# Layer 0's butterfly products in attention blocks 2, 5, 6 and 7, with three staging buffers

## The edit

The phases "exp", "down" and "con" move from blocks 4, 5 and 6 to blocks 5, 6 and 7; "up" stays in block 2. Their pieces keep their slots. The staging buffer `fout` has three copies instead of two, so that the copy of piece n waits for the store of piece n - 3 instead of n - 2, and the semaphores that count stores are three. The buffers of the loads, `fmix` and `fwide`, are three as before. VectorE's sum of the bias moves with "exp", to slot 2 of block 6.

```diff
--- before.py
+++ after.py
@@ -243,7 +243,7 @@
 
 
 PHASES = ("up", "exp", "down", "con")
-PHASE_OF = {2: "up", 4: "exp", 5: "down", 6: "con"}
+PHASE_OF = {2: "up", 5: "exp", 6: "down", 7: "con"}
 PHASE_SLOTS = (3, 3, 4, 5, 6, 7, 7, 8, 9, 10, 11, 12, 12, 13, 14, 15)
 MIX_OF = {"up": 0, "exp": 1, "down": 2, "con": 3}
 
@@ -377,7 +377,7 @@
                 wk, wv, wqT = [early.enter_context(nc.sbuf_tensor(f"{pre}_{name}", [P, DC, D], F32)) for name in ("wk", "wv", "wqT")]
             fmix = [sb(f"fmix{i}", [P, P]) for i in range(3)]
             fwide = [sb(f"fwide{i}", [P, D]) for i in range(3)]
-            fout = [sb(f"fout{i}", [P, 2, D]) for i in range(2)]
+            fout = [sb(f"fout{i}", [P, 2, D]) for i in range(3)]
             oT_s = sb("oT_s", [P, 2, FT, BLOCK], F32R)
             fill_at = lambda kind, j: PHASES.index(kind) * FI + j
             w_k, w_v = (lambda c, f: wk[:, c, f * P:(f + 1) * P]), (lambda c, n: wv[:, c, :])
@@ -535,8 +535,8 @@
                     for i in range(2):
                         sp.wait_ge(z[f"mix_kept{i}"], (MIX_OF[kind] + 1) * MIX_QUARTERS // 2 * 16)
                     if kind in ("exp", "con"):
-                        for i in range(2):
-                            sp.wait_ge(z[f"fu_kept{i}"], fill_at(kind, 0) // 2 * 16)
+                        for i in range(3):
+                            sp.wait_ge(z[f"fu_kept{i}"], (fill_at(kind, 0) - i + 2) // 3 * 16)
                     if kind == "exp":
                         sp.wait_ge(z["fu_bias"], 1)
                         sp.dma_start(s["mid_b"].rearrange("(p j) -> p j", j=FI), fbias[0][:, :]).then_inc(z["mid_b_kept"], 16)
@@ -565,8 +565,8 @@
                     to = {"up": lambda: s["mid_up"].rearrange("(p j) d -> p j d", j=FI)[:, j, :],
                           "down": lambda: s["mid_down"].rearrange("(j q) d -> q j d", q=P)[:, j, :],
                           "exp": lambda: s["wexp"][j], "con": lambda: s["wcon"].rearrange("(p j) x d -> p j (x d)", j=FI)[:, j, :]}[kind]()
-                    whole = fout[n % 2][:, :, :].rearrange("p x d -> p (x d)")
-                    sp.dma_start(to, fout[n % 2][:, 0, :] if kind in ("up", "down") else whole).then_inc(z[f"fu_kept{n % 2}"], 16)
+                    whole = fout[n % 3][:, :, :].rearrange("p x d -> p (x d)")
+                    sp.dma_start(to, fout[n % 3][:, 0, :] if kind in ("up", "down") else whole).then_inc(z[f"fu_kept{n % 3}"], 16)
 
                 def again(b, g):
                     sp.wait_ge(z["kept"], 3 * 16)
@@ -604,8 +604,8 @@
                 for b in range(BLOCKS - 1 - layer, BLOCKS):
                     finish(b)
                 if not layer:
-                    for i in range(2):
-                        sp.wait_ge(z[f"fu_kept{i}"], 2 * FI * 16)
+                    for i in range(3):
+                        sp.wait_ge(z[f"fu_kept{i}"], (4 * FI - i + 2) // 3 * 16)
                     sp.wait_ge(z["bias_kept"], 16)
                     sp.wait_ge(z["fold_kept"], 16)
                 sp.wait_ge(z["stored"], BLOCKS * 16)
@@ -819,12 +819,12 @@
                     if kind in PHASES:
                         n = fill_at(kind, i)
                         act.wait_ge(z["fused"], n + 1)
-                        if n >= 2:
-                            act.wait_ge(z[f"fu_kept{n % 2}"], n // 2 * 16)
+                        if n >= 3:
+                            act.wait_ge(z[f"fu_kept{n % 3}"], n // 3 * 16)
                         if kind in ("up", "down"):
-                            act.copy(fout[n % 2][:, 0, :], bank[:, :]).then_inc(z["fu_copied"], 1)
+                            act.copy(fout[n % 3][:, 0, :], bank[:, :]).then_inc(z["fu_copied"], 1)
                         else:
-                            act.copy(fout[n % 2][:, 0, :].bitcast(F32R), bank[:, :]).then_inc(z["fu_high"], 1)
+                            act.copy(fout[n % 3][:, 0, :].bitcast(F32R), bank[:, :]).then_inc(z["fu_high"], 1)
                     elif kind == "k":
                         act.wait_ge(z["k"], i + 1)
                         if not layer:
@@ -961,7 +961,7 @@
                     if kind in ("exp", "con"):
                         n = fill_at(kind, i)
                         dve.wait_ge(z["fu_high"], b * FI + i + 1)
-                        dve.tensor_tensor(fout[n % 2][:, 1, :].bitcast(F32R), bank[:, :], fout[n % 2][:, 0, :], ALU.subtract).then_inc(z["fu_low"], 1)
+                        dve.tensor_tensor(fout[n % 3][:, 1, :].bitcast(F32R), bank[:, :], fout[n % 3][:, 0, :], ALU.subtract).then_inc(z["fu_low"], 1)
                     elif kind in ("up", "down"):
                         return
                     elif kind == "k":
```

## The program it belongs to

```python
x = x + xattn0(layernorm(x), ctx)      # 16 heads of 32, 154 keys
x = x + ffn0(layernorm(x))
x = x + xattn1(layernorm(x), ctx)
# the second feed-forward:
h = einsum('bsd,dh->bsh', x, W_exp) + b_exp
h = butterfly(h, up_weights, 2048)
h = gelu(h + up_bias)
h = butterfly(h, down_weights, 2048)
y = einsum('bsh,hd->bsd', h, W_con) + b_con + down_bias
```

## Baseline

| what | before |
|---|---|
| median of three runs | 4552.01 us |
| the profiled execution's own time | 4555.66 us |
| its span | 4553.9 us |
| TensorE, VectorE, ScalarE, GpSimd busy over the span | 94%, 49%, 34%, 10% |
| GpSimd's last busy stretch of 500 to 600 us | 28.18 us |
| DMA share and granted clock, 600 to 695 us (block 6) | 0.47, 0.98 |
| DMA share and granted clock, 695 to 745 us (block 7) | 0.11, 1.00 |
| TensorE, ScalarE busy in the 50 us from 695 to 745 us | 45.99, 26.31 us |
| last sum of layer 0's attention into its residual | starts at 769.2 us |

### Profiler output for the unedited kernel

One profiled execution on the slowest core, in us unless ns is written; L12 is line 12 of the kernel. 1 busy time (PEld: TensorE's weight loads), 2 busy tenths in 40 slices (PEclk: granted clock), 3 DMA queues, 4 the chain that ended last, 5 costly groups with the idle time before them and its releaser, 6 DMA issues. The chain is left out here.

```text
span 4553.9 us, 59501 instructions
## 1 busy us (share of the span) xinstructions
PE 4266.8 (94%) x21688; PEld 3470.6 (76%) x21688; DVE 2216.9 (49%) x5599; ACT 1539.8 (34%) x3175; POOL 446.6 (10%) x494
## 2 busy tenths in 40 slices
PE   6989897879999999999999999789999997999999
PEld 4767665658888888888888888577777775888887
DVE  4434343768666666666666663234444433222222
ACT  4555453314121212222121211254444542333232
POOL 8888500000000000000000000000000000000000
PEclk8999998989999999999999999889999998999999
DMA  7577652727555464546464554300110005001000
GB/s 208 143 201 192 213 176 91 255 99 272 179 182 193 157 209 152 204 157 205 157 203 167 194 187 155 128 24 28 31 37 29 28 19 202 38 28 55 28 28 37
DMA packets 189371, 602.49 MB, mean 132 GB/s; under 512 B 27960, under 2 KB 40456, under 8 KB 161084
## 3 DMA queue, kind: packets, MB, share of 16 engines
q1 hardware_dynamic: 175164, 548.75, 35.1%
q0 software_dynamic: 13952, 50.34, 5.0%
HBM read 488.85 MB, written 109.20 MB: 131 GB/s over the span
## 5 line engine op out<-in xcount | busy, mean ns | idle before, releaser
L170 PE MATMUL ff_work<-ff_xnT_s,ff_w_s 128*128 128x512 f32 x4608 | 1099.7, 392 | 2.0 <-issue 1.3
L170 PEld LDWEIGHTS ff_work<-ff_xnT_s,ff_w_s 128*128 128x128 f32 x4608 | 871.9, 190 | 184.8 <-issue 2.2
L170 PE MATMUL ff_acc<-ff_w_s,ff_hid_s 128*128 128x512 f32 x3072 | 756.7, 395 | 0.0
L170 PEld LDWEIGHTS ff_acc<-ff_w_s,ff_hid_s 128*128 128x128 f32 x3072 | 570.0, 189 | 116.2
L1564 DVE TENSOR_TENSOR ff_hid_s<-ff_hid,ff_hid_s 128x512 fp32r<-128x512 f32 x256 | 176.9, 691 | 609.7 <-ACT ff_hid_s L1476 608.6
L170 PE MATMUL ff_acc<-ff_wcon,ff_room 128*128 128x512 f32 x1536 | 368.6, 390 | 0.0
L170 PE MATMUL ff_work<-ff_room,ff_wexp 128*128 128x512 f32 x1536 | 366.4, 389 | 1.6 <-DVE ff_room L1922 1.6
L768 PE MATMUL at_mixed<-at_v,at_ptS 128*128 128x66 f32 (+5 forms) x2560 | 328.8, 277 | 37.3 <-ACT at_ptS L877 37.2
L768 PEld LDWEIGHTS at_mixed<-at_v,at_ptS 128*128 128x128 f32 (+1 forms) x2560 | 322.2, 199 | 43.0 <-ACT at_ptS L877 43.0
L1503 ACT ACTIVATE ff_silu<-ff_work,ff_bg 128x512 f32<-128x512 f32 x128 | 88.3, 690 | 771.1 <-PE ff_work L170 770.9
L1030 DVE TENSOR_REDUCE at_mx<-at_score 128x4 f32<-128x616 f32 x256 | 203.0, 794 | 279.1 <-PE at_score L736 277.7
(11 more groups left out here) (192 smaller groups left out, 5449.6 us busy)
## 6 DMA issues: line engine op xcount, KB each, us to landing
ff_w_s<-scratch_w1s SPq DMA_DIRECT2D x112, 1024.0 KB, 4.8
ff_w_s<-scratch_w2s SPq DMA_DIRECT2D x224, 512.0 KB, 3.8
ff_w_s<-scratch_w1s SPq DMA_DIRECT2D x112, 512.0 KB, 4.1
at_bw<-in_up_w POOLq DMA_DIRECT2D x44, 512.0 KB, 6.1
at_bw<-in_down_w POOLq DMA_DIRECT2D x44, 512.0 KB, 6.8
ff_xin<-scratch_x SPq DMA_DIRECT2D x17, 1024.0 KB, 6.3
scratch_w1s<-ff_w_s SPq DMA_DIRECT2D x16, 1024.0 KB, 4.9
scratch_w2s<-ff_w_s SPq DMA_DIRECT2D x32, 512.0 KB, 5.6
```

Source lines behind the costliest of these rows:

```text
L170: last = pe.matmul(out, lhsT(x), rhs(y), start=start and k == 0, stop=stop and k == 2)
```

## Forecast, written ahead of the run

Layer 0's attention, about the first 770 us, was taken to run at the pace of the chain scores, maximum, exponential, transposes, weighing. Savings of 16 + 8 + 3 = 27 us off 4552 gave 4525 us, range 4511 to 4541.

## Timing with the edit

Change in run time: -0.82%.

The kernel took 4520.72 us (median of five runs, 4508.48 to 4521.89), against 4559.0 us for the kernel before in the same comparison. The difference of the medians is 38.3 us. The ratio of the two sets of runs is 0.9918, with a 95% interval of 0.9902 to 0.9933, which is 37 us; by the spans of the two profiled executions (4553.9 and 4520.0 us) it is 34 us. The 4552.01 us from which the prediction counted were the median of the first three of the five runs of the kernel before; from there the changed kernel is 31 us down. In all that follows, a ratio comes from all runs of a comparison and can differ from the quotient of the two medians by up to 0.0014.

What follows compares the result with a forecast made beforehand.

Steps and rivals of the forecast that it cites:

- the place of "exp": Layer 0's attention: "exp" costs 38 us in block 4, would cost about 22 in block 5, so 16 us saved.
- the third buffer in block 2: Block 2: of the 18.0 us "up" waited for stores, 8 saved; SyncE's own order, loads included, can't be shortened.
- the place of "con": Block 7, lacking the next block's projections: TensorE's short idles make "con" cost 14 us instead of 17, 3 saved.
- main term: Largest predicted saving: 16 us from moving "exp" from block 4 to block 5.
- the late store: Near the end of "exp"'s block: a 12.0 us wait in block 4; in block 5 the store has the queues to itself.
- left "down" at 19 us: "down", moved from block 5 to block 6, would still cost 19 us, so nothing saved.
- The strongest way to the other side: Block 5 has the same late stores, "con" delays block 7's end: nothing gained, 4556 us; within 0.3% had 0.13.

## Afterwards

### Why the prediction was right, and where its steps missed

The prediction took 27 us off 4552: 16 for the place of "exp", 8 for the third buffer in block 2 ("up") and 3 for the place of "con", which gave 4525 us, 4511 to 4541. Measured were 4520.72 us: 31 us off 4552, 37 or 38 us off the kernel before as timed in the same comparison (4559.0 us), and 34.2 us in the two profiles. Direction, range and main term were right. The terms of "con" and "down" were too small, and the 8 us of the buffer in block 2 hold as an average of several executions, not for the profiled one. The forecast lay closer to the measured time (4 us) than to the measured gain (7 to 11 us), and that is chance: the kernel before came out 7 us slower in the comparison than in the three runs from which the prediction counted.

**The main cause is that "exp" no longer waits for its own transfers, and it takes the new place and the third buffer together.** With the new places and two buffers the kernel gained 17 us (ratio 0.9963), with three buffers and the old places 17 us (0.9963), with both 37 us (0.9918). From block 4 on, where a profile is steadier, the places alone took off 13.0 us, the buffer alone 7.7, and both 30.2: 9.5 us more than the two apart. Over the 73.3 us of a block without a phase, "exp" (a phase of 16 products of GpSimd's matrices with weights, laid into one block) cost 37.8 us before and 18.7 after. With two buffers in its new block it cost 28.1, with three in its old block 32.8. With "exp" alone put back into block 4 and all else as changed, the stretch from block 4 on took 15.1 us more.

The 19.1 us that "exp" saved lie in two places. These are windows of the kernel before (busy us of TensorE, its weight loads, VectorE, ScalarE and GpSimd, then granted clock, DMA share, GB/s): slots 3 and 4, then slots 12 and 13:

```profile
409.30:430.30 21.00, 17.62 (x84) 14.64 (x85) 5.93 (x13) 9.69 (x20) 17.29 (x20) 0.67 0.83 211
...
471.50:488.10 16.60, 5.45 (x44) 4.67 (x43) 2.56 (x7) 3.54 (x9) 13.13 (x15) 0.72 1.01 337
488.10:496.30 8.20, 8.20 (x40) 6.81 (x40) 1.89 (x6) 2.66 (x7) 6.80 (x8) 0.73 0.76 188
```

and these the same slots of "exp" in the changed kernel:

```profile
481.00:496.60 15.60, 13.37 (x84) 11.11 (x84) 7.63 (x13) 9.61 (x20) 12.80 (x16) 0.89 0.71 191
...
537.80:548.80 11.00, 11.00 (x82) 9.44 (x81) 4.41 (x10) 6.23 (x16) 0.00 (x0) 1.00 0.95 361
```

The start became 5.4 us shorter and the two slots of the late store 13.8 us (24.8 to 11.0); the 41.2 us between them kept their length.

**The forecast that "exp" would cost 22 us in the new block, because it meets GpSimd's traffic only until 533 us: right in size (18.7 us, 19.1 saved, less 2.4 us by which bare block 4 is longer than block 3 was), incomplete in its cause.** It named the late store and GpSimd's traffic. Three things made block 4 dear:

- The store of a late piece was issued at 471.63 us, and its buffer was free at 486.8 us. It stood behind 1 MB of the next residual and 1 MB of x for a later block, issued on the same queue at 465.60 and 466.08 us, and shared the DMA engines with GpSimd's coefficients. In one run with those coefficients cut to 8 of 256 columns for the third and fourth matrices, the wait of 12.0 us fell to 7.2, and block 4 from 111.1 to 99.5 us. With two buffers in the new place, where GpSimd's loads have ended but the 2 MB still stand ahead, the longest wait was 4.5 us. The Trainium skill, "DMA: Bandwidth & Descriptors", section "Issuing engines are not separate DMA queues", says that transfers started by different engines run on the same 16 DMA engines and interleave; the trace agrees, as GpSimd's queue took 42.7% and SyncE's 42.5% of them from 400 to 512 us.
- The first loads of "exp" stood in SyncE's queue behind the reload of keys and values at the end of block 3, which the prediction didn't see. With three buffers in the old place and "exp" begun ahead of the last reload, it had its slots 3 and 4 in 12.9 us instead of 21.2. In the kernel before they took 21.0 us, and with less of GpSimd's traffic and the queue's order left 12.8: removing either was enough. In block 5 of the changed kernel no reload stands ahead, and GpSimd still loads; there they took 15.6 us, so a part of this stayed.
- The waits were paid a second time in clock. At the start a wait of 3.38 us for a load was followed by a slow stretch: TensorE's same 84 products kept it busy for 17.62 us, where the kernels with less of GpSimd's traffic and with "exp" begun early needed 11.76 and 11.86. TensorE stood idle for 11.15 us at the late store, and after it the granted clock was at its lower level (1.2 of 2.4 GHz; 0.50 from 487.7 to 490.0 us), as its own timeline before the change shows: ten products 128x66 took 2.34 us, and twelve of the projection 4.29, which take 3.00 from 501.43 us on.

```profile
487.66 2.34 PE L768 MATMUL at_mixed<-at_v,at_ptS 128*128 128x66 f32 x10 [11.15 <-ACT at_ptS L877]
489.81 4.29 PE L170 MATMUL at_acc<-at_xnT_s,at_wq_s 128*128 128x512 f32 x12
...
496.41 1.20 PE L768 MATMUL at_mixed<-at_v,at_ptS 128*128 128x66 f32 x10
```

The last row is the same ten products 8.8 us later, at full clock. The Trainium skill, "TensorE: Matmul & The Clock Gate", section "What's actually happening", has a clock gate that halves the rate after idle time; the trace agrees.

**The forecast of 8 us for the third buffer in block 2, of the 18.0 us that "up" waited for stores: right as an average, but not one size.** The profile after shows 4.5 us (101.7 to 97.2). Block 2 is the same program in all five profiles with three buffers, and they show 97.2, 97.0, 92.2, 90.2 and 90.0 us, a gain of 4 to 12 us from execution to execution and of 8.4 on average (the two profiles with two buffers have 101.7 and 101.4). It goes with TensorE's wait for the load of the next piece of the weights: 3.20 and 3.06 us in the two long ones, 1.46 in the middle, 0.23 and 0.42 in the short ones. ScalarE's waits for stores don't sort them: the longest block has none, the second 4.6 us, the two short ones 1.7 and 1.8.

**The forecast that counted the third buffer in block 2 alone and left "down" at 19 us: missed.** The third buffer paid in every phase of the new order: 9.4 us in "exp", 1.8 in "down", 6.9 in "con" (two buffers against three, same places, one profile each). Of these only the first is clear: with three buffers other profiles have "down" in block 6 at 88.0 us, where two buffers had 88.2, and "con" in block 7 at 85.4 and 88.4, where two had 91.3. "down" fell from 18.8 to 13.1 us over a bare block. Most of that is its place, after GpSimd's end: its slots 3 and 4 took 16.6 us at a granted clock of 0.79 before, behind a wait of 2.4 us for a load, and 12.4 us at 1.00 after.

**The forecast that "con" would save 3 us because the thin last block has idle time on TensorE: the size was too small and the reason fell.** From slot 1 of block 7 to the last sum it took 84.4 us with "con" and 75.1 without, so it cost 9.3 us where it had cost 17.1. But with two buffers it cost 16.2 us in block 7 as well. And with three buffers, moving "con" alone from block 6 to 7 took 13.7 us off one and put 13.2 us on the other. What was saved is the buffer's and the clock's (the tail after slot 13 took 32.8 us at 0.79 there and 28.8 at 0.94 in the changed kernel), not the idle slots': in block 7 of the changed kernel TensorE was busy 55.47 of 55.60 us up to slot 13.

**The strongest way to the other side, in which late stores come again behind the residual in block 5:** its mechanism is real but small, and the third buffer met it. With two buffers in block 5 ScalarE waited 4.5 us for the store behind the residual's loads; two more waits, of 2.4 and 4.2 us, came before those loads, while GpSimd's still ran.

The terms add up by the two profiles: "exp" 19.1, "con" 7.8, "down" 5.7, block 2 4.5, less 2.4 for the bare block and 0.6 for a later start, together 34.1 of 34.2 us. The prediction's sum fell 7 us short of that, because what it missed on "con" and "down" outweighed block 2, which gained less than forecast in this execution. The medians differ by 4 us more than the profiles; 3.3 of these lie with the kernel before, whose median was 4559.0 us and whose profiled execution took 4555.66. Three comparisons gave that kernel 4559.0, 4551.51 and 4555.82 us, and what moves it by these few microseconds isn't shown.

### What to carry to other kernels

Background work that needs its own loads and stores is best put where other traffic has ended and where no bulk reload stands ahead of it in the issuing queue; look at both, as here removing either mended the start. When a buffer is added against a wait for stores, look at what waits next: beside the traffic the wait for stores became largely one for loads (12.7 to 4.2 us, and 3.4 to 7.0 us), and only together with the better place did it pay in full. Price a phase as a block with it minus a block without it, and count a stall on TensorE with the slow clock behind it.

### What the runs showed of the hardware

A short wait can go with a loss of more than twice its length. In block 2 with three buffers, a wait of 3.20 us for a load went with a block of 97.2 us at a granted clock of 0.95, and one of 0.23 us with 90.2 us at 1.00: 3 us of wait, 7 us of time, all of it in the block's last three slots. After the longer wait TensorE's products ran at half clock for some 10 us, as the changed kernel's timeline shows:

```profile
300.80 1.13 PE L708 MATMUL at_acc<-at_fwide,at_fmix 128*128 128x512 f32 x2 [3.20 <-DMA at_fwide<-in_W_expT]
...
304.61 2.18 PE L768 MATMUL at_mixed<-at_v,at_ptS 128*128 128x66 f32 x10
...
312.06 1.20 PE L768 MATMUL at_mixed<-at_v,at_ptS 128*128 128x66 f32 x10
```

Over the whole block TensorE is busy for 89.71 us in the changed kernel; in the one with three buffers and the old places the window is

```profile
223.80:314.00 90.20, 85.26 (x501) 62.54 (x502) 31.48 (x71) 51.84 (x133) 75.78 (x83) 1.00 0.79 228
```

Both do the same work there, so the same program can differ by 7 us where one load lands late; the timed runs of the kernel with old places and three buffers span 4518.66 to 4544.31 us. The lowest run of the changed kernel, 4508.48 us beside four at 4520.18 to 4521.89, would fit such an execution, which isn't shown.
